# Cross attention: maxima rows earlier in the DMA order, x quantised an iteration ahead, outputs quantised later

### Which function is being tuned?

```python
def _qdq(x):
    s = jnp.maximum(jnp.max(jnp.abs(x), axis=-1, keepdims=True) / 127.0, 1e-08)
    return jnp.clip(jnp.round(x / s), -127.0, 127.0) * s
```

### What does the change do?

The rows of maxima are issued by SyncE ahead of the row group j = 3, where they came after it. The int8 rounding of x of batch i+2 moves from the end of iteration i to its first slots, in two parts around the first `normalise`, so x is ready one iteration before it is used; its statistics are taken one iteration sooner. The first half of the outputs is quantised after `top_low`, where it was in the middle of the maxima, and each half gets a buffer of its own. The turning of that half moves behind the last `values`, and group 3 of queries and keys trade their banks. GpSimd adds the bias to x between its second and third low part. The loop is written out.

```diff
-    A = (("x", 0), ("scale", 0), ("turn", 1), ("proj", 1), ("k", 1), ("k", 2), ("turn", 0), ("k", 3), ("proj", 0))
-    B = (("x", 1), ("q", 0), ("k", 0), ("q", 1), ("q", 2), ("top", 0), ("q", 3), ("v", 0), ("v", 1))
+    A = (("x", 0), ("scale", 0), ("turn", 1), ("proj", 1), ("k", 1), ("k", 2), ("q", 3), ("turn", 0), ("proj", 0))
+    B = (("x", 1), ("q", 0), ("k", 0), ("q", 1), ("q", 2), ("top", 0), ("k", 3), ("v", 0), ("v", 1))
...
-        for i in (-1, 0, 1):
-            step(i, i % 2)
-        with eng.Fori(1, NB // 2 - 1) as m:
-            for par in range(2):
-                step(m * 2 + par, par)
-        for i in range(NB - 2, NB + 2):
+        for i in range(-1, NB + 2):
             step(i, i % 2)
...
-        cOn, cOs = rowb[:, 4, :], rowb[:, 5, :]
+        cOn, cOs = [rowb[:, 4, :], cst[:, C_MUL:C_MUL + D]], rowb[:, 5, :]
...
                 if behind:
                     values(i, before, 6)
-                    turn_out(i, 0)
                 if ahead:
                     queries(i, 3)
                     keys(i, 3)
                 if behind:
                     values(i, before, 7)
+                    turn_out(i, 0)
...
-                if st.has(i, "turn", 0):
-                    out_turned(i, 0)
                 if ahead:
                     query_high(i, 3)
                     key_high(i, 3)
+                if st.has(i, "turn", 0):
+                    out_turned(i, 0)
...
-            def quantise_x(b):
+            def normalise_x(b):
                 for t in range(TT):
                     last = ln_apply(dve, st, b, t, cxn)
                 ch.done(last)
                 int8_steps(dve, ch, cxn, step_x, step_r)
+
+            def quantise_x(b):
                 ch.done(in_int8(dve, ch, cxn, XQ, step_r, TT))
...
                 if ahead:
                     query(i, 0)
+                if after:
+                    normalise_x(i + 2)
                 if behind:
                     normalise(i, 0, 0)
                 if ahead:
                     key_low(i, 0)
+                if after:
+                    quantise_x(i + 2)
                 if st.has(i, "proj", 1):
                     residual(i, 1)
                 for u in range(8):
...
-                    if after and u == 1:
-                        ln_stats(dve, ch, st, i + 2)
+                    if i <= NB - 4 and u == 1:
+                        ln_stats(dve, ch, st, i + 3)
...
-                    if behind and u == 3:
-                        quantise_out(i, 0)
                 if now:
                     top_low(i)
+                if behind:
+                    quantise_out(i, 0)
                 if ahead:
                     query(i, 3)
                     key_low(i, 3)
...
                 if behind:
                     quantise_out(i, 1)
-                if after:
-                    quantise_x(i + 2)
...
+            normalise_x(0)
             quantise_x(0)
+            ln_stats(dve, ch, st, 1)
             st.over(dve, step)
...
                     for j in range(KT_D):
+                        if j == 2:
+                            add_bias(i + 1)
                         pool.wait_ge(st.q_high, i * 4 + (j + 5))
...
+                for j in range(KT_D):
+                    if j == 3 and st.has(i, "top"):
+                        sp.wait_ge(st.top_high, i + 1)
+                        sp.dma_start(QST[par][ROWS:ROWS + 1, :, :].bitcast(F32), TOPH[0:NH0, :].bitcast(F32)).then_inc(st.top_rows, 16)
+                        sp.wait_ge(st.top_low, i + 1)
+                        sp.dma_start(QST[par][ROWS + 1:ROWS + 2, :, :].bitcast(F32), TOPL[0:NH0, :].bitcast(F32)).then_inc(st.top_rows, 16)
+                    if not st.has(i, "q"):
+                        continue
+                    sp.wait_ge(st.q_high, i * 4 + (j + 5))
...
-                if st.has(i, "top"):
-                    sp.wait_ge(st.top_high, i + 1)
-                    sp.dma_start(QST[par][ROWS:ROWS + 1, :, :].bitcast(F32), TOPH[0:NH0, :].bitcast(F32)).then_inc(st.top_rows, 16)
-                    sp.wait_ge(st.top_low, i + 1)
-                    sp.dma_start(QST[par][ROWS + 1:ROWS + 2, :, :].bitcast(F32), TOPL[0:NH0, :].bitcast(F32)).then_inc(st.top_rows, 16)
```

More of the change, by code:

```diff
@@ L257, in has @@
     def has(self, i, kind, n=0):
-        if not isinstance(i, int):
-            return True
         first, last = {("turn", 0): (1, NB), ("proj", 0): (1, NB), ("turn", 1): (2, NB + 1), ("proj", 1): (2, NB + 1),
@@ L269, in use @@
     def use(self, i, kind, n):
-        if not isinstance(i, int):
-            return i * 9 + (self.use(2, kind, n) - 18)
         mine = self.B if self.bank(kind, n) else self.A
@@ L1065, in fill @@
                 use = st.use(i, kind, n)
-                if not (isinstance(use, int) and use == 0):
+                if use:
                     pe.wait_ge(st.free[st.bank(kind, n)], use)
@@ L1078, in scores @@
                     pe.wait_ge(st.scores_done, i * 8 + (u - 1))
-                elif not (isinstance(i, int) and i == 0):
+                elif i > 0:
                     pe.wait_ge(st.probs_ready, i * 8 + (u - 1))
@@ L1091, in values @@
                     pe.wait_ge(st.probs_ready, i * 8 + (2 * j - 6))
-                first = isinstance(i, int) and i == 1
+                first = i == 1
                 if u % 2 == 0 and not (first and t == 0):
@@ L1153, in keys @@
                     pe.wait_ge(ctx_loaded, i * 16 + 32)
-                    if isinstance(i, int) and i == -1:
+                    if i == -1:
                         pe.wait_ge(st.weights_ready, 1)
@@ L1247, in rows_out @@
                     act.wait_ge(st.rows[j - 2], i * 96 + 192)
-                elif not (isinstance(i, int) and i == -1):
+                elif i > -1:
                     act.wait_ge(st.rows[j + 2], i * 96 + 96)
@@ L1258, in query_high @@
                 act.wait_ge(st.q_scaled, i * 4 + (j + 5))
-                if not (isinstance(i, int) and i == -1 and j == 0):
+                if i > -1 or j:
                     act.wait_ge(st.q_low, i * 4 + (j + 4))
@@ L1281, in step @@
                         taken("x", t, act.copy(xqT[:, :, t * P:(t + 1) * P], blocks(full(i, "x", t))))
-                    if not (isinstance(i, int) and i == -1):
+                    if i > -1:
                         act.wait_ge(st.q_scaled, i * 4 + 4)
@@ L1341, in normalise @@
                 ch.done(dve.reciprocal(crinv, o[:, :, DH0]))
-                ch.done(dve.tensor_tensor(cOn[:, half * D // 2:(half + 1) * D // 2].rearrange("p (h d) -> p h d", h=8), o[:, :, 0:DH0],
+                ch.done(dve.tensor_tensor(cOn[t][:, half * D // 2:(half + 1) * D // 2].rearrange("p (h d) -> p h d", h=8), o[:, :, 0:DH0],
                                           crinv.rearrange("p (h o) -> p h o", o=1).to_broadcast([P, 8, DH0]), ALU.mult))
@@ L1346, in quantise_out @@
             def quantise_out(i, t):
-                row = cOn.rearrange("p (o d) -> p o d", o=1)
+                row = cOn[t].rearrange("p (o d) -> p o d", o=1)
                 int8_steps(dve, ch, row, step_o[:, t:t + 1], step_s)
                 in_int8(dve, ch, row, OQ.rearrange("p (o d) -> p o d", o=1), step_s, 1).then_inc(st.on_ready, 1)
-            def quantise_x(b):
+            def normalise_x(b):
                 for t in range(TT):
@@ L1381, in query @@
                     dve.wait_ge(st.free[st.bank("scale", 0)], st.use(i, "scale", 0) + 1)
-                if not (isinstance(i, int) and i == -1 and j < 2):
+                if i > -1 or j >= 2:
                     dve.wait_ge(st.q_high, i * 4 + (j + 3))
@@ L1403, in step @@
                 now, ahead, behind = st.has(i, "top"), st.has(i, "q"), st.has(i, "values")
-                after = not isinstance(i, int) or i <= NB - 3
+                after = i <= NB - 3
                 ch.fresh()
@@ L1454, in pool_cross, with add_bias @@
             st = cross
+            def add_bias(b):
+                pool.wait_ge(st.xn_ready, b + 1)
+                for t in range(TT):
+                    pool.tensor_tensor(X[:, TT * b + t, :], X[:, TT * b + t, :], rowb[:, BP, :], ALU.add
+                                       ).then_inc(st.biased, 1)
             def step(i, par):
@@ L1462, in step @@
                                            ).then_inc(st.q_low, 1)
[L1463 to L1469, removed]
+                if i <= NB - 4:
+                    ln_newton(pool, ch, st, i + 3)
             ch.fresh()
@@ L1479, in pool_cross @@
             ch.fresh()
-            ln_newton(pool, ch, st, 0)
+            for b in range(2):
+                ln_newton(pool, ch, st, b)
             st.over(pool, step)
@@ L1492, in step @@
             def step(i, par):
[L1493 to L1504, removed]
@@ L1505, in step @@
-                if st.has(i, "top"):
-                    sp.wait_ge(st.top_high, i + 1)
-                    sp.dma_start(QST[par][ROWS:ROWS + 1, :, :].bitcast(F32), TOPH[0:NH0, :].bitcast(F32)).then_inc(st.top_rows, 16)
```

(17 more changed lines are left out.)

### Where does the old version spend its time?

One profiled execution on the slowest core, in us unless ns is written; L12 is line 12 of the kernel. 1 busy time (PEld: TensorE's weight loads), 2 busy tenths in 40 slices (PEclk: granted clock), 3 DMA queues, 4 the chain that ended last, 5 costly groups with the idle time before them and its releaser, 6 DMA issues. The chain is left out here.

```text
span 2886.2 us, 38582 instructions
## 1 busy us (share of the span) xinstructions
PE 2422.6 (84%) x11992; PEld 1842.6 (64%) x11992; DVE 1863.0 (65%) x2917; ACT 1330.2 (46%) x2991; POOL 500.7 (17%) x997
## 2 busy tenths in 40 slices
PE   5998888826899999999857777787639999999993
PEld 3666666613477667767636566576538888888882
DVE  4688888878444444444343444543439999999995
ACT  2544444415244444444412222221238888888881
POOL 1011112124233222332121111100330000000004
PEclk9999999858999999999877787885569999999996
DMA  4000000014000000000042222220330412322005
GB/s 188 1 1 7 7 15 7 8 51 186 1 1 1 0 0 0 0 0 0 8 77 65 58 52 51 59 45 26 167 113 30 184 52 116 116 116 116 29 22 185
DMA packets 58191, 156.12 MB, mean 54 GB/s; under 512 B 7745, under 2 KB 32577, under 8 KB 53889
## 3 DMA queue, kind: packets, MB, share of 16 engines
q1 hardware_dynamic: 39248, 107.68, 11.7%
q0 software_dynamic: 7632, 27.00, 2.6%
q10 hardware_dynamic: 11232, 20.45, 2.1%
HBM read 96.65 MB, written 33.03 MB: 45 GB/s over the span
## 5 line engine op out<-in xcount | busy, mean ns | idle before, releaser
L789 ACT ACTIVATE scr<-scr,small 128x136 f32<-128x136 f32 (+2 forms) x768 | 315.7, 412 | 459.7 <-DVE small L848 459.7
L2149 DVE TENSOR_TENSOR ring<-W,ring 128x1024 fp32r<-128x1024 f32 x390 | 456.0, 1218 | 37.6 <-ACT ring_last L2105 21.6
L2105 ACT CAST ring<-W 128x1024 fp32r x390 | 397.5, 1052 | 123.3 <-PE ps L2029 117.4
L625 PE MATMUL ps<-scr,W 128*128 128x256 f32 (+1 forms) x1408 | 349.5, 394 | 15.7 <-DVE scr L894 3.0
L625 PE MATMUL ps<-W,scr 128*128 128x512 f32 x640 | 316.4, 643 | 17.2 <-DVE scr L906 9.3
L625 PEld LDWEIGHTS ps<-scr,W 128*128 128x128 f32 (+1 forms) x1408 | 259.2, 193 | 77.1 <-issue 18.4
L625 PEld LDWEIGHTS ps<-W,scr 128*128 128x128 f32 x640 | 126.8, 207 | 163.3 <-issue 139.6
L2027 PE MATMUL ps<-ring,rows_turned 128*128 128x512 f32 x546 | 217.0, 398 | 6.4 <-DVE ring L2149 6.4
L679 PE MATMUL ps<-W,scr 128*128 128x272 f32 (+1 forms) x640 | 216.8, 438 | 0.9 <-ACTq L768 0.5
L2029 PE MATMUL ps<-ring,rows_turned 128*128 128x512 f32 x546 | 214.0, 392 | 0.0
L2028 PE MATMUL ps<-ring,rows_turned 128*128 128x512 f32 x546 | 213.7, 391 | 0.0
(11 more groups left out here) (270 smaller groups left out, 4696.6 us busy)
## 6 DMA issues: line engine op xcount, KB each, us to landing
W<-in_w SPq DMA_DIRECT2D x16, 2048.0 KB, 12.7
W<-in_wo SPq DMA_DIRECT2D x8, 2048.0 KB, 17.9
sorted_rows<-scr POOLq DMA_DIRECT2D x1, 9984.0 KB, 42.4
rowb<-sorted_rows ACTq DMA_DIRECT2D x39, 256.0 KB, 2.7
expert_rows<-scr ACTq DMA_DIRECT2D x39, 256.0 KB, 2.0
query_rows<-q_high SPq DMA_DIRECT2D x64, 128.0 KB, 3.0
key_rows<-k_high SPq DMA_DIRECT2D x64, 128.0 KB, 3.2
W<-in_w_qkv SPq DMA_DIRECT2D x2, 3072.0 KB, 12.5
```

The lines of the kernel that those rows point to most:

```text
L625: last = pe.matmul(o, w(k), x(k), start=(k == 0), stop=(k == KT_D - 1))
L789: last = act.activation(PR[:, u % 2, h, 0:nk], SP[:, u % 2, h, 0:nk], ACT.Exp, bias=negmax[:, u % 2, h:h + 1], accum_out=rsum[:, t, 4 * w ...
L2105: act.copy(ring[slot][:, 0, :], chunk_of_weights(off[c >= UPS], c)).then_inc(ex["chunk_high"], 1)
L2149: dve.tensor_tensor(ring[slot][:, 1, :], chunk_of_weights(off[c >= UPS], c), ring[slot][:, 0, :].bitcast(F32), ALU.subtract).then_inc(ex[" ...
```

### How long did it take before?

| quantity | value |
|---|---|
| median of 3 runs | 2885.5 us (2882.21 to 2887.34) |
| profiled execution's own time | 2887.99 us |
| its span | 2886.2 us |
| its mean granted TensorE clock | 0.891 |
| TensorE matmul busy | 2422.6 us (84%) |
| VectorE busy | 1863.0 us (65%) |
| ScalarE busy | 1330.2 us (46%) |
| GpSimd busy | 500.7 us (17%) |

### What did the forecast say?

No engine is full; a chain between engines sets the iteration, with TensorE standing still at three places. 5.5 + 6.0 + 0 = 11.5 us, perhaps 1 more; 7 x 12.3 = 86 us, so 2800 us, 8 in 10 between 2768 and 2832.

### Did it help?

Run time went down by 3.7%.

The changed kernel takes 2779.12 us (median of 4 runs, 2776.54 to 2780.46), the kernel before beside it 2886.42 us. The ratio is 0.9625, 95% interval [0.9605, 0.9645]: 107 us less. The forecast was 2800 us, with a range of 2768 to 2832.

A forecast was written before the change was run, and what follows sets the result against it.

The forecast's parts named there:

- The wait for the rows of maxima: Before turned_scores: issuing the maxima's low part about 5.9 us sooner removes nearly all of a 5.9 us wait, 5.5 in the sum.
- The wait for x: Before turn_x at iteration's end: 6.1 us wait goes, 6.0 in the sum; moved work starts the maxima about 2.3 us later.
- The first outputs quantised later: Maxima stretch, bound by VectorE: gives back about 2.5 us, paying for the later start; last query about 1 us later, covered.
- the clock's term: Where TensorE restarts after the waits: perhaps 1 us more an iteration from a higher clock (0.57 in the second gap).
- The count of iterations: Seven iterations have both waits, each gaining 12.3 us: 86 us in all.
- The rival way: Both waits only move, holding up the next slots: about 3 us more for each of seven iterations, 2907 us; slower: chance 0.04.

### Why was the prediction right, and where it was too small?

**The main cause.** TensorE no longer stands still for the rows of maxima and for x in the steady iterations, and because it doesn't, its granted clock falls less. In five steady iterations its idle time went from 15.9 to 4.1 us an iteration and the time of the same matmuls from 51.0 to 46.7 us: 11.8 + 4.3 = 16.1 us an iteration. (With nine matmul records that the trace of the changed kernel lacks, an estimated 0.4 us an iteration, it would be 12.2 + 3.9.) With three moves put back together (rows of maxima late, x rounded at the end, outputs quantised between the maxima) the time was that of the kernel before (ratio 1.0009 [0.9996, 1.0021]), so the rest of the change by itself gives nothing.

**The wait for the rows of maxima** (forecast: nearly all of 5.9 us goes, since SyncE can issue them ahead of the last row group). Right in the steady iterations, where no wait for them is left; in the iteration ahead of those 3.7 of 8.3 us stayed. With only that order put back 6.6 us of wait an iteration returned and the kernel took 2848.3 us.

**The wait for x** (forecast: 6.1 us goes, and the moved work starts the maxima about 2.3 us later). Right on both counts. No wait for x is left, and in the iteration read VectorE starts the first maxima 4.8 us behind the first scores, where it was 2.4. So a wait of 2.6 us stands before the third group of scores. What it costs was not counted in full: behind it the way from the third to the fifth group of scores takes 8.3 us at a granted clock of 0.50, and 4.35 us at 1.00 in the seventh iteration with scores, where no x is rounded and TensorE doesn't wait there. With the rounding put back 6.0 us an iteration returned, no wait for the maxima was longer than 1.1 us, and the kernel took 2826.7 us.

**The first outputs quantised later** (forecast: about 2.5 us out of a stretch that VectorE sets, paying for the later maxima; the last query comes about 1 us later, which TensorE covers). In idle time this roughly holds: the waits for maxima are 15.5 us in five iterations before and 17.5 after, and the last query comes 3.1 us behind the low maxima instead of 2.1 without a wait of TensorE for it. Its worth was underrated all the same. With the outputs alone quantised between the maxima again the kernel took 2812.4 us, 33 more, and of 5.5 us an iteration only 1.3 were idle time; 4.2 were slower matmuls.

**What failed is the size of the clock's term.** The forecast allowed "perhaps 1 us more where TensorE restarts at a higher clock"; it was 4.3 us an iteration, or 3.9 by the estimate above. The rows that show it stood in the timeline before. Behind the wait for the rows of maxima the first turned scores took 1.23 us and the projections behind them 5.75 (L625; start, us, engine, line):

```profile
1659.83 5.75 PE L625 MATMUL ps<-W,scr 128*128 128x512 f32 x8
```

In the changed kernel they took 0.72 and 3.60 us: 2.7 us for one standstill in this iteration. Behind the wait for x it was about 2.1 us more. The granted clock was 0.50 for the first 5.2 us behind the first wait, and 1.00 in the changed kernel. That the standstill is the reason, and not the transfers or the operands, is shown by the kernel before with ten idle matmuls in each of its two long waits: no wait ended sooner (31.0 and 30.9 us in five iterations with the idle matmuls in them, 31.0 and 30.4 before), the matmuls behind the first took 0.74 and 3.60 us at a granted clock of 1.00, and the kernel was 25 us faster. The Trainium skill, page "TensorE: Matmul & The Clock Gate", section "What's actually happening", says the same of the mechanism: the engine has two clocks, 1.2 and 2.4 GHz, the low one is the default, and activity releases it. The traces agree, with 1.20 to 1.23 us at a granted clock of 0.50 against 0.72 to 0.74 us at 1.00 for the same four matmul records.

**The count of iterations** (forecast: seven times 12.3 us, though its terms add up to 11.5 and 1, or 12.5). The five steady iterations gave 80.5 us, and 7.6 us came before them. The stretch from the seventh iteration with scores to the stage's end, which the forecast had counted as one of its seven, gave 19.4 us, as the windows view shows (length, then busy us of PE, PEld, DVE, ACT and POOL, then granted clock, DMA share, GB/s; before, then after):

```profile
1879.60:2014.16 134.56, 115.48 (x636) 100.63 (x636) 56.11 (x103) 29.46 (x42) 5.35 (x6) 0.70 0.11 25
```

```profile
1791.45:1906.65 115.20, 102.08 (x630) 90.24 (x636) 56.29 (x103) 29.29 (x42) 5.37 (x6) 0.78 0.13 29
```

6.0 us of it is idle time and 13.4 us matmul time (less the six records that are missing in the second line), at a granted clock of 0.78 instead of 0.70. How much of that belongs to the change is open: with x alone put back this stretch took 128.2 us, though its idle time was nearly the same as in the changed kernel (12.9 and 13.1 us).

So 107 us came instead of 86: 19 us more in the five steady iterations, 7 more in the last stretch, 5 less at the start. The last two are not foreseen by any term of the sum, so that the total stayed inside the range is in part luck. The rival way, that both waits only move into the next slots, was right for 2.6 us of idle time and wrong for the rest.

### What carries over to other kernels?

Price a standstill of TensorE by two rows: the idle time in front of the waiting matmul, and that matmul's and its followers' times against the same operation elsewhere in the trace. Here the second part was about a quarter of the gain in the steady iterations. Do not add up what several such repairs give one at a time: sending the maxima early was worth 40 us as the first of three and 69 us as the last. And look at what moved work leaves behind: in the changed kernel the moved rounding of x leaves a wait of 2.6 us and about 4 us of slower matmuls behind it in the iteration read, time that could still be gained. Among transfers issued by one engine, those that the next matmul needs go ahead of those for the next iteration.

### What did the runs show of the hardware?

The clock stayed low well after a standstill had ended, and it also fell without one. In the changed kernel, behind the wait of 2.6 us for the first maxima, scores, values and projections ran slowly from 1652.0 to 1661.3 us with no break (1.20, 3.46, 1.20, 3.62 and 1.23 us), at a granted clock of 0.51. And in its last stretch TensorE ran 128x33 value matmuls back to back from 1878.2 us on, where the same two records went from 0.39 to 0.61 us in the middle. The granted clock was 1.00 from 1878.2 to 1882.6 and 0.50 from 1883.2 to 1890.0, with TensorE busy all the time (timeline of the changed kernel):

```profile
1882.65 0.39 PE L1089 MATMUL ps<-scr,W 128*128 128x33 f32 x2
1882.87 0.49 PE L1089 MATMUL ps<-W 128*128 128x33 f32 x2
1883.18 0.62 PE L1089 MATMUL ps<-scr,W 128*128 128x33 f32 x2
```

In contrast, the 1.5 us left idle behind the ten 256-column matmuls that were put into the kernel before cost nothing: the granted clock stayed at 1.00 and the matmul behind took 0.74 us.
